# Hub scores in two steps, y split two steps sooner, four products of the second layer inside the attention's last steps, sums of y ordered at 5 slots per unpacking

## The chip, the cores and the metric

The kernel runs on one core of a Trainium2 chip. The metric is the device time of one execution in microseconds (us). Five engines run their own instruction lists side by side and wait for each other by semaphores: TensorE (PE, matrix products), VectorE (DVE), ScalarE (ACT), GpSimd (POOL, which here issues the gathers and scatters) and SyncE (SP, which here issues most plain transfers).

## The reference, cut to what matters

There are 8192 nodes with 128 features each and an 8192 by 8192 matrix of zeros and ones, `adj`, about one entry in a thousand set, with a few nodes (the first rows and columns) that have very many neighbours.

```
h  = relu(layernorm(x));  H = h @ W0.T + b0
e  = leaky_relu(adj * s + adj * r.T)           # s = H a_s, r = H a_r
x1 = x + softmax(where(adj > 0, e, -9e15)) @ H # attention over the neighbours
y  = relu(layernorm(x1)) @ W1
p  = relu(adj @ y + b1)                        # second layer
out = x1 + max over the neighbours of p        # per feature
```

Three stages follow from it: the attention that makes x1 and y, the second layer that makes p, and the maximum over gathered rows of p.

## The kernel before, in words

The 8192 rows are 64 tiles of 128. Tile 0 (the hub tile, nodes 0 to 127) has so many neighbours that it is done densely; the rows of the other 63 tiles are sorted by degree within four groups and cut into 63 ranked tiles q = 0..62, each with a fixed number of neighbour slots (`SLOTS`, from 41 down to 2). One gather instruction of POOL brings one slot: 128 rows of 512 bytes, one for each partition.

**The attention** goes in steps n. `STEP[q]` says in which step ranked tile q is worked on; the last one, q = 62, is at step 74, and steps run to 76. In a step ACT and DVE make the scores of that step's tiles, PE sums the scaled rows of the tiles of the step before (`sum_slots`, L1108), and the tiles of two steps before are normalized, turned by PE (`turn_rows`, L1130) and multiplied by W1 (`times_w1`, L1136); ACT writes the rows of y (`tile_rows`, L901). POOL's list is `gather_h(q)` (L699) for every q, and between them `scatter_y` (L709), which sends a tile's y to the table and waits for ACT's `tile_rows`; `BEHIND` says behind which gather each scatter stands. From q = 54 on, POOL meets scatters whose y is made only in that very step, so steps and gathers wait for each other in turn.

**The hub tile** is worked on in the same steps on DVE (`dense_scores`, L1522 to L1529, eight pieces of 1024 columns, two in each of the steps 64 to 67), then ACT (`dense_exponents`, L908, at the end of step 67), then PE and ACT in turn (`dense_transpose`, `dense_keep`, `dense_sum`, four pieces in each of the steps 68 to 71) and at step 72 `dense_close` and `dense_norm`. Its row of y is the one for which the splits wait.

**The second layer** for the first 28 tiles of rows is a dense product: 7 batches of 4 tiles, each with 8 blocks of words, so 56 products. For each product DVE unpacks bits into one of three buffers (`unpack`, L1580; number n waits until product n - 3 is done) and PE makes 24 matmuls of 128x512 (L1225). PE needs y as three bf16 parts: `split_y` (L1561 to L1567) makes them in 16 pieces that SP loads, pieces 0 to 11 as soon as the hub row and the tiles to 46 are stored, the last four when all of y is stored. In the kernel before, the splits stand in the steps from 73 on, two a step, with the first three unpackings between them, and all 56 products stand behind the last step.

For the other 36 ranked tiles (m = 0..35, 191 slots) POOL gathers rows of y (`gather_y`, L732), DVE sums the slots and makes p (`sum_rows`, L1499 and L1639 to L1643), and POOL scatters the result (`scatter_p`, L739). POOL may be at most four tiles ahead: the scatter of m - 3, which stands behind the gathers of m, waits for the sum of m - 3. DVE's order is written out: after unpacking n it does the sums of `sums_behind(n)`. An engine works its list strictly in order, so a sum that waits for its gathers holds up every later unpacking, and an unpacking that waits for PE holds up every later sum.

**The maximum** begins when all 56 products are counted (`s_bitsfree`), the last batch of p is stored and POOL's own scatters are done: POOL then gathers rows of p (L757, L773) for the rest of the run.

Of the kernel before, what the change touches and what calls it, by code (L numbers as in the profile page):

```python
# [12 lines left out]
D = 128  # L13
T = N // P
WORDS = 1024
PLANES = N // WORDS
BLOCKS = WORDS // P
# [38 lines left out]
DENSE_BATCHES = DENSE // BATCH  # L56
# [65 lines left out]
def gathered_by(slots):  # L122
# [7 lines left out]
Y_SLOTS = A_SLOTS[DENSE_FROM:]  # L130
# [20 lines left out]
BEHIND = [5, 6, 8, 8, 9, 11, 11, 12, 14, 14, 16, 16, 17, 17, 17, 17, 20, 21, 23, 24, 25, 26, 27, 27, 30, 30, 31,  # L151
    32, 33, 35, 35, 36, 38, 38, 40, 40, 41, 44, 44, 47, 47, 47, 47, 49, 49, 51, 51, 52, 53, 54, 56, 56, 58,
    58, 61, 61, 62, 62, 62, 62, 62, 62, 62]
HUB_SCORES, HUB_SUMS, HUB_NORM = T, T + 4, T + 8
LAST = max(STEP[-1] + 2, HUB_NORM + 1)
AT_STEP = {n: [q for q in range(NR) if STEP[q] == n] for n in range(-3, LAST + 1)}
SCATTER_BEHIND = {n: [q for q in range(NR) if BEHIND[q] == n] for n in range(NR)}
# [4 lines left out]
BLOCK_ORDER = [1, 2, 3, 4, 5, 0, 6, 7]  # L162
# [1 line left out]
SPLIT_LAST = {0: 46, 12: 62}  # L164
EARLY = 12

FIRST_BITS = [2, 4, 6]
LATER_SPLITS = {4: (12, 13), 5: (14, 15)}

TURN_P = 3  # L170
# [66 lines left out]

def sums_behind(step):

    return [m for m in range(len(Y_SLOTS)) if min((sum(Y_SLOTS[:m + 1]) + m + 8) * 9 // 32, DENSE_BATCHES * BLOCKS - 1) == step]  # L240

# [7 lines left out]
def build(nc, x, adj, W0, b0, a_s, a_r, W1, b1, out):  # L251
    ctx = ExitStack()
    with ctx:
# [198 lines left out]
        s_split = sem("s_split")  # L452
# [584 lines left out]
        def _(pe):  # L1037
# [6 lines left out]
            def pack(n):  # L1044
                if n >= 2:
                    pe.wait_ge(s_drained, n - 1)
                pe.wait_ge(s_a[n % 2], 16 * CHUNKS * (n // 2 + 1))
                for h in range(2):
                    rows = a_half[:, n % 2, h * 4 * WORDS:(h + 1) * 4 * WORDS, 1].rearrange(
                        "p (g k n) -> p g k n", k=PLANES, n=P)  # L1050
                    for k in range(PLANES):
                        last = pe.matmul(psV[n % 2][:, h * BANK:(h + 1) * BANK].rearrange("p (g n) -> p g n", n=P),  # L1052
                                         bit_ident[:, k, :], rows[:, :, k, :],
                                         start=(k == 0), stop=(k == PLANES - 1))
                last.then_inc(s_packed, 1)
# [77 lines left out]
            def times_w1(n):  # L1133
                pe.wait_ge(s_copied, TURNS[n] + 1)
                for q in AT_STEP[n - 2]:
                    last = pe.matmul(psT[:, 2 + q % 2, :], hT[0][:, q % BATCH, :], w1_sb[:], start=True, stop=True)  # L1136
                last.then_inc(s_times, 1)
# [21 lines left out]
            def dense_norm(l, t):  # L1159
# [2 lines left out]
                pe.wait_ge(s_hstep[l], t * 8 + 4)  # L1162
                pe.matmul(psV[0][:, D:2 * D], hub_nT, w1_sb[:], start=True, stop=True).then_inc(s_hstep[l], 1)

            pack(0)
            number_words(0)
            for n in range(LAST + 1):
                if n + 1 < T:
                    pack(n + 1)
                if n + 1 < T - 1:  # L1170
                    number_words(n + 1)
                for q in AT_STEP[n - 1]:
                    sum_slots(q)
                if n in TURNS:
                    turn_rows(n)
                for i in range(2):
                    if 2 <= n <= 9:
                        transpose_rows(2 * n - 4 + i)
                    if 3 <= n <= 10:
                        times_w0(2 * n - 6 + i)  # L1180
                if n in DENSE_STEP:
                    transpose_words(n)
                if n in TURNS:
                    times_w1(n)
                if n == 11:
                    mean_row()
                if n == 13:
                    pe.wait_ge(s_neutral, 1)
                    pe.transpose(psH[0][0:T, 0:P], rs_col[:, :, 0], ident[:]).then_inc(s_rT, 1)
                if n in ENDS:  # L1190
                    if n == ENDS[0]:
                        pe.wait_ge(s_rTsb, 1)
                    count_classes(ENDS.index(n))
                if HUB_SUMS <= n < HUB_NORM:
                    if n == HUB_SUMS:
                        pe.wait_ge(s_wt, DENSE)
                        pe.wait_ge(s_onehot, 4)
                    for c in range(4 * (n - HUB_SUMS), 4 * (n - HUB_SUMS) + 4):
                        dense_transpose(0, 0, c)
                        if c > 0:  # L1200
                            dense_sum(0, 0, c - 1)
                if n == HUB_NORM:
                    dense_sum(0, 0, BATCHES - 1)
                    dense_norm(0, 0)
# [10 lines left out]
            for c in range(DENSE_BATCHES):  # L1215
                if c >= 2:
                    pe.wait_ge(s_relu, c - 1)
                for i, b in enumerate(BLOCK_ORDER):
                    if c == 0:
                        pe.wait_ge(s_split, 2 * i + 2)  # L1220
                    pe.wait_ge(s_bits, c * BLOCKS + i + 1)
                    for k in range(PLANES):
                        at = (b * PLANES + k) * D
                        for part in range(3):
                            last = pe.matmul(psA[c % 2], y_part[part][:, at:at + D],  # L1225
                                             bit_rows[(c * BLOCKS + i) % 3][:, k, :],
                                             start=(i == 0 and k == 0 and part == 0),
                                             stop=(i == BLOCKS - 1 and k == PLANES - 1 and part == 2))
                    last.then_inc(s_bitsfree, 1)
                    if c > 0 and i == TURN_P:  # L1230
                        transpose_p(c - 1)
            transpose_p(DENSE_BATCHES - 1)
# [50 lines left out]
        def _(dve):  # L1283
# [228 lines left out]
            def dense_scores(l, t, c):  # L1512
                if c == 0:
                    if l == 0:
                        dve.wait_ge(s_hin[0], 32)
                        dve.wait_ge(s_a[1], 16 * CHUNKS * (T // 2))
                    else:
                        dve.wait_ge(s_hin[1], (t + 1) * 48)
                r = a_buf[:, 0, c * WORDS:(c + 1) * WORDS]
                a = a_buf[:, 1, c * WORDS:(c + 1) * WORDS]  # L1520
                s = rs_col[:, 0, 1:2] if l == 0 else rs_col[:, bass.ds(t, 1), 1]
                dve.tensor_scalar(V[:], r, s, None, ALU.add)  # L1522
                dve.drain()
                dve.scalar_tensor_tensor(V[:], V[:], ALPHA, V[:], ALU.mult, ALU.max)
                dve.tensor_scalar(r, a, 0.0, MASKED, ALU.is_equal, ALU.mult)
                dve.drain()
                dve.tensor_tensor(r, r, V[:], ALU.add)
                dve.drain()
                dve.reduce_max(hub_m[:, c:c + 1], r, axis=AX.X)  # L1529
                if c == PLANES - 1:  # L1530
                    dve.drain()
                    dve.reduce_max(hub_neg[:], hub_m[:], axis=AX.X)
                    dve.drain()
                    dve.tensor_scalar(hub_neg[:], hub_neg[:], -1.0, None, ALU.mult)
                    dve.drain().then_inc(s_hmax[l], 1)
# [50 lines left out]
            for n in range(LAST + 1):  # L1586
                if n < 8:
                    statistics(n)
                if n - 1 in ENDS:
                    rank_rows(ENDS.index(n - 1))  # L1590
                if n < T - 1:
                    extract(n)
                if n < 8:
                    shifts(n)
                if n == 10:
                    mean_column()
                if n == 12:
                    mean_row()
                if n in ENDS:
                    classify(ENDS.index(n))  # L1600
                for q in AT_STEP[n]:
                    scores(q)
                if n == STEP[-1]:
                    for g in range(2, NG):
                        lists = srec_u[g][:, :, LIST:]
                        dve.tensor_scalar(lists, lists, 2.0, None, ALU.mult)
                    dve.drain().then_inc(s_doubled, 1)
                for q in AT_STEP[n - 1]:
                    close(q)
                for q in AT_STEP[n] if n >= T else []:  # L1610
                    scale_rows(q)
                if n == T:
                    dve.memset(over_list, 0.0).then_inc(s_overmax, 1)
                if HUB_SCORES <= n < HUB_SUMS:
                    dense_scores(0, 0, 2 * (n - HUB_SCORES))
                    dense_scores(0, 0, 2 * (n - HUB_SCORES) + 1)
                if n == HUB_NORM:
                    dense_close(0, 0)
                for _ in range(SPLITS.get(n, 0)):
                    split_y(splits)  # L1620
                    splits += 1
                    if splits in FIRST_BITS:
                        unpack(FIRST_BITS.index(splits))
# [238 lines left out]
```

## Time and profile before

| what | value |
|---|---|
| median of 3 runs | 2609.76 us (2609.41 to 2613.0) |
| the profiled execution, its own time | 2615.97 us |
| its span | 2614.1 us |
| PE busy | 1287.7 us (49%) |
| DVE busy | 1496.0 us (57%) |
| ACT busy | 464.8 us (18%) |
| POOL busy | 1420.6 us (54%) |
| mean granted TensorE clock | 0.729 of full |

Times in the trace count from the start of the span. A row of a timeline has start, length, engine, line, operation, tiles and the number of instructions merged; in brackets stands the idle time of the engine before the row and what ended it. "issue" means that the profile shows nothing that the engine waited for, and "remote" that the release came from something which the profile cannot name. No engine is busy for more than 57% of the span, so the stages have to be read one by one. The second layer lies between about 1370 and 1762 us, the hub tile's work between 1181 and 1341 us.

### The profile page before, as it was taken

What the parts mean: (1) busy time and instruction counts of PE and PEld (TensorE: products, weight loads), DVE (VectorE), ACT (ScalarE), POOL (GpSimd) and SP (SyncE); (2) the same over time, 40 slices, a digit from 0 to 9 for tenths busy, and PEclk for the clock granted to TensorE, in tenths of its full rate; (3) what the DMA queues carried; (4) which work ended last, traced back from release to release, by engine and by line L of the source; (5) the groups of instructions that cost most, each with busy time, mean ns of one, the idle gap of its engine ahead of it and who ended that gap; (6) DMA issues with size and microseconds to landing.
All of it is one profiled execution on the core that took longest, in us unless ns stands there. A gap on an engine that the chain in (4) does not pass through costs nothing.

```text
span 2614.1 us, 18622 instructions
## 1 busy us (share of the span) xinstructions
PE 1287.7 (49%) x5093; PEld 674.4 (26%) x5093; DVE 1496.0 (57%) x3498; ACT 464.8 (18%) x1561; POOL 1420.6 (54%) x1465
## 2 busy tenths in 40 slices
PE   3765236555253645543455997851532212474047
PEld 1442024313041412333442442320111100232013
DVE  6988758866442625436245563444757754893234
ACT  1541135502121403452450000000000000000000
POOL 0002655561746563557536556367757775567763
PEclk8887567777675877765677998885776555697568
DMA  9999848787683979952342222114212321222221
GB/s 347 398 373 412 288 128 308 294 300 304 234 307 101 352 254 374 364 193 57 82 139 77 77 78 67 29 45 94 51 46 67 92 76 36 55 52 52 72 69 44
DMA packets 165882, 443.40 MB, mean 170 GB/s; under 512 B 32658, under 2 KB 95941, under 8 KB 132878
## 3 DMA queue, kind: packets, MB, share of 16 engines
q1 hardware_dynamic: 83102, 307.91, 30.8%
q0 software_dynamic: 49360, 108.63, 16.5%
q10 hardware_dynamic: 33312, 25.63, 3.2%
q8 instruction: 43, 0.70, 0.1%
q14 instruction: 65, 0.53, 0.1%
HBM read 404.00 MB, written 37.98 MB: 169 GB/s over the span
## 4 chain that ended last, share of the span: by engine, by line
another core or an unknown queue 23%; PE 22%; issue 15%; DVE 14%; POOL 11%; ACT 6%; DMA 6%; SPq 3%; ACTq 0%; DVEq 0%; POOLq 0%
PE psV L1225 10%; POOL ring L773 6%; POOL rec_all L773 4%; DMA a_buf<-in_adj 4%; PE psV L1052 3%; PE psH L1108 3%; ACT ring L865 2%; SPq L494 2%; PE psV L1246 2%; DVE a_buf L1691 1%; DVE trec L1499 1%; DVE a_buf L1694 1%; DVE V L1684 1%; DVE a_buf L1681 1%
## 5 line engine op out<-in xcount | busy, mean ns | idle before, releaser
L699 POOL DMA_INDIRECT ring<-h_table,srec x505 | 495.0, 980 | 286.3 <-issue 150.9
L1052 PE MATMUL psV<-a_buf,bit_ident 128*128 128x512 bf16 x1024 | 322.5, 481 | 210.2 <-DMA a_buf<-in_adj 145.4
L773 POOL DMA_INDIRECT rec_all<-p_table,srec x325 | 321.8, 990 | 185.2 <-issue 98.1
L1246 PE MATMUL psV<-a_buf,trec 128*128 128x512 f32 (+1 forms) x398 | 234.4, 744 | 249.0 <-issue 116.4
L1108 PE MATMUL psH<-ring,ident 128*128 128x128 f32 x1010 | 164.6, 327 | 146.5 <-issue 88.0
L1225 PE MATMUL psV<-rec_all,a_buf 128*128 128x512 bf16 x888 | 209.7, 389 | 51.5 <-issue 50.7
L1052 PEld LDWEIGHTS psV<-a_buf,bit_ident 128*128 128x128 bf16 x1024 | 116.6, 116 | 398.2 <-issue 296.1
L732 POOL DMA_INDIRECT ring<-y_table,srec x191 | 184.9, 968 | 60.9 <-issue 60.6
L1108 PEld LDWEIGHTS psH<-ring,ident 128*128 128x128 f32 x1010 | 156.7, 240 | 158.5 <-issue 148.4
L1246 PEld LDWEIGHTS psV<-a_buf,trec 128*128 128x128 f32 x398 | 94.1, 244 | 386.2 <-issue 232.4
L1246 PE MATMUL psH<-a_buf,trec 128*128 128x512 f32 x124 | 78.9, 770 | 216.0 <-DVE trec L1499 84.2
L773 POOL DMA_INDIRECT ring<-p_table,srec x154 | 150.3, 976 | 48.5 <-issue 46.7
L709 POOL DMA_INDIRECT y_table<-trec,srec x63 | 63.6, 1010 | 165.4 <-ACT trec L901 149.5
L1778 DVE TENSOR_SCALAR a_buf<-a_buf,bits 128x1024 f32<-128x1024 f32 (+1 forms) x146 | 97.7, 700 | 82.8 <-remote 61.3
L1225 PEld LDWEIGHTS psV<-rec_all,a_buf 128*128 128x128 bf16 x888 | 87.3, 99 | 169.4 <-issue 71.4
L865 ACT ACTIVATE ring<-ring,prob 128x128 f32<-128x128 f32 x423 | 129.0, 389 | 6.1 <-issue 4.7
L1580 DVE TENSOR_SCALAR rec_all<-a_buf 128x512 uint16<-128x512 uint16 x296 | 68.0, 300 | 105.6 <-remote 37.8
L1383 DVE MAX8 words<-psV 128x8 f32<-128x1024 f32 x63 | 77.0, 1222 | 74.7 <-remote 52.2
L1136 PE MATMUL psT<-w_sb,hT 128*128 128x128 f32 x126 | 34.8, 403 | 153.2 <-ACT hT L890 98.5
L1017 ACT ACTIVATE hn<-psV 128x512 f32<-128x512 f32 (+1 forms) x12 | 6.8, 587 | 571.4 <-PE psV L1246 452.0
L1225 PE MATMUL psV<-wbuf,a_buf 128*128 128x512 bf16 x456 | 105.4, 389 | 3.3 <-issue 2.6
L685 POOL DMA_INDIRECT records<-rec_all,rank x63 | 60.8, 965 | 81.5 <-DVE rank L1472 63.2
(258 smaller groups left out, 2299.2 us busy)
## 6 DMA issues: line engine op xcount, KB each, us to landing
a_buf<-in_adj SPq DMA_DIRECT2D x256, 1024.0 KB
ring<-h_table,srec POOLq DMA_INDIRECT x505
trec<-records ACTq DMA_DIRECT2D x63, 128.0 KB
packed<-wbuf ACTq DMA_DIRECT2D x28, 256.0 KB
a_buf<-packed SPq DMA_DIRECT2D x7, 1024.0 KB
rec_all<-p_table,srec POOLq DMA_INDIRECT x325
h_table<-stage POOLq DMA_DIRECT2D x16, 258.0 KB, 8.1
a_buf<-r_row SPq DMA_DIRECT2D x1, 4096.0 KB
```

The lines of the kernel that those rows point to most:

```text
L699: pool.indirect_dma_start(ring[:, A_AT[q] + j, :], None, h_table, bass.IndirectOffsetOnAxis(srec_u[g][:, i, LIST + j:LIST + j + 1], 0)).th ...
L709: pool.indirect_dma_start(y_table, bass.IndirectOffsetOnAxis(srec_u[g][:, i, ROW1:ROW1 + 1], 0), trec[:, q % RECORDS, :], None).then_inc(s ...
L732: pool.indirect_dma_start(ring[:, Y_AT[m] + j, 0:D], None, y_table.rearrange("n (two d) -> (n two) d", two=2), bass.IndirectOffsetOnAxis(s ...
L773: pool.indirect_dma_start(ring[:, at + j, 0:D] if at < RING else side[:, at - RING + j, :], None, p_table, bass.IndirectOffsetOnAxis(slot, ...
L865: act.activation(row, row, ACT.Copy, scale=prob[q % 2][:, j:j + 1])
L1052: last = pe.matmul(psV[n % 2][:, h * BANK:(h + 1) * BANK].rearrange("p (g n) -> p g n", n=P), bit_ident[:, k, :], rows[:, :, k, :], start= ...
L1108: pe.matmul(psH[q % 2][:, 0:D], ident[:], ring[:, A_AT[q] + j, 0:D], start=(j == 0), stop=False)
L1225: last = pe.matmul(psA[c % 2], y_part[part][:, at:at + D], bit_rows[(c * BLOCKS + i) % 3][:, k, :], start=(i == 0 and k == 0 and part == 0 ...
L1246: pe.matmul(psO[b % len(psO)][:, 0:width], results[:, n % RESULTS, :], hot[:, c % HOT, at:at + width], start=(ranked_tile(n) == FIRST[g]), ...
L1383: dve.max(words[:, 0:8], src).then_inc(s_own, 1)
L1580: last = dve.tensor_scalar(bit_rows[n % 3][:, k, :].bitcast(U16).rearrange("p (u n) -> p u n", n=P), words_in[c % 2][:, :, b * P:(b + 1) * ...
L1778: dve.tensor_scalar(hot[:, c % HOT, 0:width], hub_iota[:, 0:width], hot_row[:, hot_column(g, i, j):hot_column(g, i, j) + 1], None, ALU.is_ ...
```

## The change

- `HUB_SUMS` and `HUB_NORM` are two steps sooner (66 and 70); DVE makes four pieces of hub scores in each of the steps 64 and 65 in place of two in each of the steps 64 to 67. The exponents of the hub tile follow at the end of step 65 on ACT, its sums in the steps 66 to 69.
- The splits of y follow `HUB_NORM`, so they stand in the steps 71 to 76, two a step. Five unpackings in place of three stand between them (behind the splits 2, 4, 6, 10 and 12).
- The first four products of the second layer stand on PE at the end of the steps 73, 74, 75 and 76. The other 52 stand where all 56 stood.
- `sums_behind`: the sum of tile m stands behind unpacking (S + m + 24) // 5, where S is the number of slots up to and with tile m. Before, it was (S + m + 8) * 9 // 32. In both it is at most 55.

```diff
-HUB_SCORES, HUB_SUMS, HUB_NORM = T, T + 4, T + 8
+HUB_SCORES, HUB_SUMS, HUB_NORM = T, T + 2, T + 6
...
-FIRST_BITS = [2, 4, 6]
+FIRST_BITS = [2, 4, 6, 10, 12]
+PRODUCTS = {HUB_NORM + 3 + i: i for i in range(4)}
...
-    return [m for m in range(len(Y_SLOTS)) if min((sum(Y_SLOTS[:m + 1]) + m + 8) * 9 // 32, DENSE_BATCHES * BLOCKS - 1) == step]
+    return [m for m in range(len(Y_SLOTS)) if min((sum(Y_SLOTS[:m + 1]) + m + 24) // 5, DENSE_BATCHES * BLOCKS - 1) == step]
...
+            def product(c, i):
+                b = BLOCK_ORDER[i]
+                if c == 0:
+                    pe.wait_ge(s_split, 2 * i + 2)
+                pe.wait_ge(s_bits, c * BLOCKS + i + 1)
+                for k in range(PLANES):
+                    at = (b * PLANES + k) * D
+                    for part in range(3):
+                        last = pe.matmul(psA[c % 2], y_part[part][:, at:at + D],
...
+                last.then_inc(s_bitsfree, 1)
...
+                if n in PRODUCTS:
+                    product(0, PRODUCTS[n])
...
+                for i in range(BLOCKS):
+                    if c * BLOCKS + i >= len(PRODUCTS):
+                        product(c, i)
...
-                    dense_scores(0, 0, 2 * (n - HUB_SCORES))
-                    dense_scores(0, 0, 2 * (n - HUB_SCORES) + 1)
+                    for c in range(4 * (n - HUB_SCORES), 4 * (n - HUB_SCORES) + 4):
+                        dense_scores(0, 0, c)
```

## Rows read from the trace of the kernel before

**Rows 1.** The chain that ended last, second layer's end: start, length, what

```profile
1715.38 46.02 another core or an unknown queue
```

**Rows 2.** Timeline of PE in the second layer

```profile
1370.30 7.24 PE L1225 MATMUL psV<-wbuf,a_buf 128*128 128x512 bf16 x24 [0.72 <-ACT trec L901]
...
1397.55 0.38 PE L1225 MATMUL psV<-rec_all,a_buf 128*128 128x512 bf16 x1
...
1428.35 9.73 PE L1225 MATMUL psV<-rec_all,a_buf 128*128 128x512 bf16 x35 [0.81 <-issue]
...
1476.28 10.52 PE L1225 MATMUL psV<-rec_all,a_buf 128*128 128x512 bf16 x48
1486.64 5.34 PE L1225 MATMUL psV<-wbuf,a_buf 128*128 128x512 bf16 x24
...
1601.91 5.20 PE L1225 MATMUL psV<-rec_all,a_buf 128*128 128x512 bf16 x22
...
1646.67 5.61 PE L1225 MATMUL psV<-wbuf,a_buf 128*128 128x512 bf16 x24
...
1730.69 5.34 PE L1225 MATMUL psV<-rec_all,a_buf 128*128 128x512 bf16 x24
```

**Rows 3.** Stretches: length, busy (x count) of PE PEld DVE ACT POOL, clock, DMA

```profile
1470.00:1607.00 137.00, 136.87 (x642) 62.92 (x640) 80.48 (x272) 4.46 (x7) 78.92 (x81) 1.00 0.24 69
1607.00:1642.00 35.00, 9.71 (x19) 1.78 (x18) 3.27 (x12) 0.00 (x0) 23.98 (x26) 0.54 0.35 80
```

**Rows 4.** Timeline of POOL in the second layer

```profile
1374.13 1.09 POOL L732 DMA_INDIRECT ring<-y_table,srec  x1 [2.66 <-issue]
...
1422.51 0.94 POOL L732 DMA_INDIRECT ring<-y_table,srec  x1 [0.30 <-issue]
1435.47 0.99 POOL L739 DMA_INDIRECT p_table<-rec_all,srec  x1 [12.03 <-DVE rec_all L1643]
...
1637.65 0.94 POOL L732 DMA_INDIRECT ring<-y_table,srec  x1 [0.30 <-issue]
1663.76 0.98 POOL L739 DMA_INDIRECT p_table<-rec_all,srec  x1 [25.16 <-DVE rec_all L1643]
...
1756.11 1.07 POOL L739 DMA_INDIRECT p_table<-rec_all,srec  x1 [0.49 <-issue]
1761.46 0.98 POOL L750 IOTA a_buf<- 128x1024 int32 x1 [4.28 <-remote]
```

**Rows 5.** Waits in the second layer: us in total, times, longest

```profile
POOL p_table L739 <- DVE rec_all L1643: 99.3, 20, 25.2
```

**Rows 6.** Timeline of DVE in the second layer

```profile
1429.22 1.71 DVE L1580 TENSOR_SCALAR wbuf<-a_buf 128x512 uint16<-128x512 uint16 x8 [10.52 <-remote]
...
1644.75 1.71 DVE L1580 TENSOR_SCALAR rec_all<-a_buf 128x512 uint16<-128x512 uint16 x8 [23.39 <-remote]
```

**Rows 7.** The costliest groups of instructions: the gathers of y

```profile
L732 POOL DMA_INDIRECT ring<-y_table,srec x191 | 184.9, 968 | 60.9 <-issue 60.6
```

**Rows 8.** Timeline of POOL in the attention's last steps

```profile
1182.63 1.70 POOL L699 DMA_INDIRECT ring<-h_table,srec  x1 [0.30 <-issue]
...
1288.59 0.99 POOL L709 DMA_INDIRECT y_table<-trec,srec  x1 [14.87 <-ACT trec L901]
```

**Rows 9.** Timeline of DVE in the steps 64 and 65

```profile
1181.47 0.74 DVE L1522 TENSOR_SCALAR V<-a_buf,rs_col 128x1024 f32<-128x1024 f32 x1
...
1186.63 0.74 DVE L1522 TENSOR_SCALAR V<-a_buf,rs_col 128x1024 f32<-128x1024 f32 x1
...
1202.14 0.17 DVE L1484 SCALAR_TENSOR_TENSOR e_sc<-e_sc 128x15 f32<-128x15 f32 x1 [10.16 <-ACT e_sc L849]
```

**Rows 10.** Timeline of ACT: hub exponents, first rows of y of two steps

```profile
1248.02 1.15 ACT L908 ACTIVATE a_buf<-a_buf,hub_neg 128x1024 f32<-128x1024 f32 x1 [12.23 <-DVEq L1535]
...
1333.43 0.37 ACT L901 ACTIVATE rec_all<-psT,t_rstd 128x128 f32<-128x128 f32 x1 [0.84 <-PE psT L1136]
...
1345.91 0.37 ACT L901 ACTIVATE rec_all<-psT,t_rstd 128x128 f32<-128x128 f32 x1 [0.80 <-PE psT L1136]
```

More of the change, by code:

```diff
@@ L1163, in dense_norm @@
                 pe.matmul(psV[0][:, D:2 * D], hub_nT, w1_sb[:], start=True, stop=True).then_inc(s_hstep[l], 1)
+            def product(c, i):
[7 more added lines that the diff above has]
+                        last = pe.matmul(psA[c % 2], y_part[part][:, at:at + D],
+                                         bit_rows[(c * BLOCKS + i) % 3][:, k, :],
+                                         start=(i == 0 and k == 0 and part == 0),
+                                         stop=(i == BLOCKS - 1 and k == PLANES - 1 and part == 2))
+                last.then_inc(s_bitsfree, 1)
             pack(0)
@@ L1217, in _ @@
                     pe.wait_ge(s_relu, c - 1)
[L1218 to L1229, printed above, removed]
+                for i in range(BLOCKS):
+                    if c * BLOCKS + i >= len(PRODUCTS):
+                        product(c, i)
                     if c > 0 and i == TURN_P:
```

## The prediction

> **What bounds the kernel now.** I read the chain of waits first, then the waits and the timelines of the second layer, engine by engine. The chain ends that layer with 46.02 us that it cannot name [rows 1]; the timelines name them. POOL, PE and DVE share this layer, and the maximum behind it begins when the last product is counted: POOL's first instruction behind that count starts at 1761.46 [rows 4].
>
> PE's own pace is 10.36 us for two products (1476.28 to 1486.64 [rows 2]), so 5.18 us each; 56 of them are 290.1 us. From 1370.30 to 1761.4 it takes 391.1 us. Where are the other 101? In three places. At 1397.55 the matmuls, until then back to back, come singly; the run goes on at 1428.35, and 13 matmuls took 30.8 us in place of 2.8: 28 us. The 48 matmuls that start at 1601.91 should end at 1612.3, and the next product starts at 1646.67: 34.4 us. The last product is issued at 1730.69 and should be done at 1736.0, but is counted at 1761.4: 25.4 us [rows 2, 4]. That is 87.8 us; the rest is a slow beginning and small gaps. Between 1470 and 1607 PE is busy for 136.87 of 137 us at a granted clock of 1.00 (2.4 GHz); between 1607 and 1642 for 9.71 of 35, and the clock falls to 0.54, almost wholly 1.2 GHz, behind the pause and not ahead of it [rows 3].
>
> What stands beside the three places is POOL. A gather costs 0.94 + 0.30 = 1.25 us, a scatter 1.29 [rows 4]. POOL issues without a pause from 1374.13 to 1423.5, up to 1638.6, and up to 1757.2, and each time PE is released some 4 us after the last issue: 1428.35, about 1642, 1761.4 [rows 2, 4]. In the good stretch POOL is busy for only 78.92 of 137 us [rows 3], because the scatter behind each tile waits for DVE's sum: 99.3 us in 20 waits [rows 5]. So I read: when gathers follow each other unbroken for some 10 to 15 us (1374 to about 1388), PE's completions come several times slower, until POOL pauses. DVE suffers it as waits for the release of a buffer, 10.52 and 23.39 us [rows 6], and POOL is stopped at last by DVE, 12.03 and 25.16 us [rows 4]. The trace shows the coincidence three times, not its cause.
>
> **The sums' order.** Before, a sum's place advances one unpacking for 32/9 = 3.56 units (slots plus tiles), which POOL issues in 3.56 x 1.25 = 4.5 us, less than PE's 5.18: PE sets the pace and POOL waits a little at every tile, which is the pause that keeps PE free. After it is 5 units, 6.3 us of POOL, more than 5.18: DVE's list now waits for gathers, and POOL is stopped only when PE is already slow. Two costs follow.
>
> First, POOL's time. 191 gathers [rows 7] are 238.8 us and 36 scatters 46.4, together 285.2. A run lasts 10 to 15 us until PE slows and then as long as the tiles it may be ahead: three tiles of about 6 slots, 3 x (6 x 1.25 + 1.29) = 26 us; so about 38 us a run, 7.5 runs, 7 stops. A stop ends 4 us after the last issue, plus one product (5.18), an unpacking (1.71) and part of a sum: 11 to 12 us, near the 12.03 seen [rows 4, 6]. I take 7 x 11.5 = 80 us, against 99.3 before. Ends: 7 x 8 = 56, and 7 x 15 = 105.
>
> Second, the tail. The last sums stand behind unpackings 48, 48, 49 and 50, and the unpackings 51 to 55 only behind them. These four tiles need few gathers (3 to 4 issues, 4 to 5 us each), so PE has 7 products before it when the last sum is done: 7 x 5.18 = 36.3 us with no gathers beside them. Before, all unpackings were issued by then and POOL's last work lay beside PE's (1757.2 and 1761.4). The ends are 5 products (26) and 7 products with the first two at 1.2 GHz, priced by the first row of PE, 7.24 [rows 2]: 40.
>
> **The four products.** They take 4 x 5.18 = 20.7 us from PE's list behind the steps. In the steps 73 to 76 each costs 5.18 to 7.24 us behind `times_w1` and in front of the next step's sums; there the step waits on ACT and DVE anyway, DVE having the same two splits a step as before, and an unpacking of 1.71 in some [rows 6]. I count +2 us for the end of y and a finished fourth product about 8 us behind it, where before the second was then ending: a lead of 10 us for PE. It buys nothing once the sums wait for gathers, since from then on POOL sets the pace. Ends for the end of y: -6 (all hidden) and +20 (all four at 7.24 on the path, less 9).
>
> **Hub scores.** One piece is 5.16 us (1181.47 to 1186.63 [rows 9]). Two more in step 64 fill the 10.16 us in which DVE waits for a gather [rows 9]: free. Two more in step 65 delay step 66 on DVE, and ACT then holds the exponents (8 x 1.15 = 9.2 us [rows 10]) in step 65, so step 66's scores come some 20 us later. For that the block in step 67 is gone, 12.23 us of waiting [rows 10] and the same 9.2. POOL goes on gathering and meets the late y at the scatters near 1255; before, it met its wait, 14.87 us, at 1288.59 [rows 8]. I expect the steps to be level again by then, within 5 us. The hub's last chain moves from step 72 to step 70, where a gather is awaited anyway; before, rows of y came 12.5 us apart there (1333.43 to 1345.91 [rows 10]), and about 6 us of that can go. The four products take them back. SP's loads for the splits stand behind the hub's row in both kernels and come two steps sooner; the last four splits still wait for the last scatter, and DVE, now free sooner, waits for them about those 6 us while PE is still behind it: nothing in the sum.
>
> A gather issued while DVE scores the hub takes 1.70 us [rows 8] in place of 0.94: 16 pieces of such instructions before and after, so POOL loses the same, sooner.
>
> **The sum.** Gathers of y begin at 1374.1 + 2 = 1376. POOL ends at 1376 + 285 + 80 = 1741; the last sum is done about 1740; the products end at 1740 + 36.3 = 1776.6, against 1761.4: +15. The maximum behind it moves as a whole. The profiled execution would take 2616 + 15 = 2631; it lies 6.2 above the median, so the median becomes 2609.8 + 15 = 2625. The ends of the terms, not all at once, give 2600 to 2650.
>
> **A rule that speaks against it.** The Trainium skill, SBUF — State Buffer, section Who interferes with whom, says that DMA never contends with a compute engine and that PE and ACT never wait on anyone. By that rule the three places would not be POOL's doing. The trace differs: three unbroken runs, three slow stretches of PE, each released behind the run's end [rows 2, 4]. What the rule would give here is the first rival.
>
> **The rivals.** (1) PE's slow stretches are not tied to the gathers and cost the same 87.8 us. Then PE is the bound and the four products count: fifth product from about 1380, 52 x 5.18 = 269.4, + 87.8 + 2.6 for six turns of p, 1740: -21.6, so 2588. For it: the chain runs over PE's line here. Against: the coincidence. (2) The slow stretches vanish, since PE now waits between products: 1376 + 285 + 2 + 36.3 = 1699, -62, 2548. Against: DVE's work slows POOL hardly, a gather costs 0.94 to 1.09 us whatever DVE does [rows 4], so its runs stay unbroken. (3) Slower by another place: the 20 us by which step 66 is late on ACT are not made up, because gathers and steps hold each other from there; it decides if POOL's wait at a scatter begins before 1255. Then all lies 20 us later: 2645. (4) Lead and tail cancel and the time stays.
>
> **How the numbers follow.** Forecast 0.58 (its own range 2605 to 2650), rival 1 0.16, rival 2 0.09, rival 3 0.12, rival 4 0.05. A measurement here tells about 0.2%, 5 us, from no change. The forecast's case splits into 0.46 slower, 0.08 same, 0.04 faster; with rivals 1 and 2 faster is 0.29, with rival 4 same is 0.13, with rival 3 slower is 0.58. The range 2580 to 2650 leaves out rival 2, a part of rival 1 and the far end of 3.
>
> **What would show it.** Right: POOL's waits at the scatters of p are fewer and longer, 8 to 15 us each, some 80 in all; six or more slow stretches of PE; POOL's last scatter 30 to 40 us ahead of the last product; DVE waiting for gathers in front of sums from the first tiles on; end of y within 1365 to 1380. Wrong: PE at 5.18 us a product through unbroken runs (then rival 2), slow stretches without runs (rival 1), an end of y past 1385 (rival 3).

## The result and the profile after

The changed kernel took 2623.56 us against 2610.58 (medians of 12 runs each): ratio 1.005, 95% interval 1.0033 to 1.0068, so 13 us slower. The forecast was 2625 from 2609.8. The profiled execution took 2628.9, span 2627.1. The maximum stage moved as a whole: from the first instruction behind the last product to the end it is 2614.1 - 1761.46 = 852.6 us before [rows 4] and 2627.1 - 1774.73 = 852.4 after. All of the difference lies ahead of it.

POOL in the second layer, timeline after (start, length, engine, line, operation, count; in brackets the idle time before and what ended it); it answers to [rows 4]:

```profile
1367.36 1.03 POOL L733 DMA_INDIRECT ring<-y_table,srec  x1 [2.62 <-issue]
...
1425.63 0.94 POOL L733 DMA_INDIRECT ring<-y_table,srec  x1 [0.30 <-issue]
1438.49 0.99 POOL L740 DMA_INDIRECT p_table<-rec_all,srec  x1 [11.92 <-DVE rec_all L1651]
...
1461.97 0.99 POOL L740 DMA_INDIRECT p_table<-rec_all,srec  x1 [4.63 <-DVE rec_all L1651]
...
1736.10 0.96 POOL L740 DMA_INDIRECT p_table<-rec_all,srec  x1 [3.17 <-DVE rec_all L1651]
1774.73 0.98 POOL L751 IOTA a_buf<- 128x1024 int32 x1 [37.67 <-PE psV L1174]
```

The last row is the tail: POOL is done at 1737.06 and PE works on for 37.67 us. Before, POOL ended at 1757.2 and PE 4 us behind it: POOL now ends 20 us sooner and the stage 13 us later.

PE in the same stretch, after; it answers to [rows 2]:

```profile
1362.99 5.34 PE L1174 MATMUL psV<-wbuf,a_buf 128*128 128x512 bf16 x24 [0.49 <-DVE wbuf L1588]
1369.25 5.34 PE L1174 MATMUL psV<-rec_all,a_buf 128*128 128x512 bf16 x24 [0.92 <-DVE rec_all L1588]
...
1383.05 5.34 PE L1174 MATMUL psV<-wbuf,a_buf 128*128 128x512 bf16 x24 [1.20 <-issue]
1388.22 1.03 PE L1174 MATMUL psV<-rec_all,a_buf 128*128 128x512 bf16 x4
1389.96 0.38 PE L1174 MATMUL psV<-rec_all,a_buf 128*128 128x512 bf16 x1 [0.71 <-issue]
...
1406.76 0.58 PE L1174 MATMUL psV<-rec_all,a_buf 128*128 128x512 bf16 x1 [2.21 <-issue]
...
1430.56 10.33 PE L1174 MATMUL psV<-rec_all,a_buf 128*128 128x512 bf16 x28 [1.51 <-issue]
...
1459.72 4.27 PE L1174 MATMUL psV<-wbuf,a_buf 128*128 128x512 bf16 x19 [0.34 <-issue]
1463.83 10.52 PE L1174 MATMUL psV<-rec_all,a_buf 128*128 128x512 bf16 x48
1474.19 4.75 PE L1174 MATMUL psV<-wbuf,a_buf 128*128 128x512 bf16 x21
1479.78 0.38 PE L1174 MATMUL psV<-wbuf,a_buf 128*128 128x512 bf16 x1 [0.83 <-issue]
```

The first run of gathers, 1367.36 to 1426.6, has its slow stretch from 1389 to 1430: one matmul in 2.1 to 2.8 us in place of 0.22. The fourth early product ends at 1368.3 and the fifth starts at 1369.25, where before the first started at 1370.30: PE has a lead of about four products. From 1369.25 to 1774.73 are 405.5 us; 52 products of 5.18 and six turns of p of 0.44 are 272. So PE loses 133 us, against 391.1 - 290.1 - 2.6 = 98 before. The lead of 21 us is eaten by 35 us more of loss.

Waits in the second layer (engine, line, for whom: us in total, times, longest). After:

```profile
POOL p_table L740 <- DVE rec_all L1651: 85.1, 13, 12.3
DVE rec_all L1588 <- PE psV L1174: 85.5, 13, 39.3
DVE wbuf L1588 <- PE psV L1174: 56.1, 8, 36.5
DVE squares L1507 <- DMA ring<-y_table,srec: 5.2, 1, 5.2
PE psV L1174 <- issue: 94.8, 68, 2.4
PE psV L1174 <- DVE rec_all L1588: 0.9, 1, 0.9
```

and the lines of before that the fourth and fifth answer to:

```profile
DVE squares L1499 <- DMA ring<-y_table,srec: 16.0, 6, 3.6
PE psV L1225 <- issue: 53.3, 31, 2.9
```

PE waits for DVE for under 1 us there; most of what it loses stands as "issue", idle time with no named cause, 94.8 us against 53.3. DVE waits for PE, POOL for DVE.

### The profile page after: what moved, and what is told of

It is laid out like the page before. It is cut to its first block, busy times and chain, and to the rows that moved or that the text cites. A ratio compares the mean times of both kernels' runs of the same rounds, so it can differ in the third digit from the quotient of the medians.

```text
span 2627.1 us, 18622 instructions
## 1 busy us (share of the span) xinstructions
PE 1285.4 (49%) x5093; PEld 658.4 (25%) x5093; DVE 1493.4 (57%) x3498; ACT 464.4 (18%) x1561; POOL 1418.6 (54%) x1465
## 4 chain that ended last, share of the span: by engine, by line
PE 22%; another core or an unknown queue 19%; DVE 18%; issue 14%; POOL 10%; DMA 8%; ACT 4%; SPq 3%; ACTq 0%; DVEq 0%; POOLq 0%
PE psV L1174 12%; DMA a_buf<-in_adj 7%; POOL ring L774 6%; POOL rec_all L774 4%; PE psV L1053 3%; PE psH L1109 3%; ACT ring L866 2%; SPq L495 2%; PE psV L1254 2%; DVE trec L1507 1%; DVE a_buf L1702 1%; DVE a_buf L1699 1%; DVE a_buf L1689 1%; DVE V L1398 1%
## 5 line engine op out<-in xcount | busy, mean ns | idle before, releaser
L1174 PE MATMUL psV<-rec_all,a_buf 128*128 128x512 bf16 x888 | 224.7, 402 | 86.8 <-issue 84.6
L1109 PE MATMUL psH<-ring,ident 128*128 128x128 f32 x1010 | 158.6, 319 | 124.3 <-remote 53.9
```

The lines of the kernel that those rows point to most:

```text
L1109: pe.matmul(psH[q % 2][:, 0:D], ident[:], ring[:, A_AT[q] + j, 0:D], start=(j == 0), stop=False)
L1174: last = pe.matmul(psA[c % 2], y_part[part][:, at:at + D], bit_rows[(c * BLOCKS + i) % 3][:, k, :], start=(i == 0 and k == 0 and part == 0 ...
```

## Which part of the change costs

The order of the sums was undone alone, done alone, and the hub's part was done alone.

```diff
-    ... min((sum(Y_SLOTS[:m + 1]) + m + 24) // 5, ...)
+    ... min((sum(Y_SLOTS[:m + 1]) + m + 8) * 9 // 32, ...)
```

> The changed kernel with the sums of y in their old order; hub moves and the four early products stay. Theory (runs): a stretch of gathers that POOL issues without a pause slows PE from about 18 us after its start until POOL pauses; the new order lets POOL go on sooner, its runs grow, and PE's slow time with them (131 us after, 101 before). With the old order the slow time should be near 100 us again, POOL's end near 1750 (6.7 us sooner than before, as its first gather is), and the kernel 5 to 20 us under the one before, so 2590 to 2605. Rival (the early products or the hub cost the time): it stays some 13 us over the one before, about 2623.

Measured: 2609.70 us against 2617.03 for the kernel before beside it, ratio 0.997 (0.9951 to 0.9989). Its waits in the stage, and then the row of POOL's timeline that ends it:

```profile
POOL p_table L740 <- DVE rec_all L1651: 88.0, 19, 12.6
PE psV L1174 <- issue: 57.2, 35, 2.2
```

```profile
1753.09 0.98 POOL L751 IOTA a_buf<- 128x1024 int32 x1 [4.57 <-remote]
```

PE's "issue" is back at 57.2 us and the tail at 4.57.

The opposite edit, the new order in the kernel before:

> The kernel before with the new order of the sums alone. Theory (runs): 15 to 25 us slower than before, 2625 to 2635, PE's slow time about 130 us. Rival (the order alone is neutral, the mixture with the early products costs): within 5 us of before.

Measured: 2646.99, ratio 1.0111 (1.0089 to 1.0133): 30 us slower, beyond what was expected. Waits, and the row that ends the stage:

```profile
POOL p_table L739 <- DVE rec_all L1643: 103.3, 12, 21.1
PE psV L1225 <- issue: 91.4, 72, 4.3
```

```profile
1798.03 0.98 POOL L750 IOTA a_buf<- 128x1024 int32 x1 [36.24 <-PE psV L1225]
```

The same tail of 36 us without any early product: the new order alone makes the loss. The rest of the change takes back 30 - 13 = 17 us of it.

The hub's part alone (the `HUB_` line and the four pieces a step):

> The kernel before with the hub's scores, sums and row two steps sooner alone; three unpackings among the splits, no early product, old sums. The first gather of y starts some 4 to 7 us sooner, and the kernel is 0 to 7 us faster. Rival (the prediction's third, the hub delays step 66 for good): 15 to 20 us slower.

Measured: 2608.66, ratio 0.9973 (0.9951 to 0.9996), some 8 us faster, a little past the expected end. Step 66 is not late for good, so the prediction's third rival is out. With the old order the early products add nothing to it: 2609.70 with them, 2608.66 without. How much sooner y is can't be read from single profiles: the first gather of y stands at 1374.13 in the kernel before and at 1362.78 in a variant of it below that differs only behind that point.

## Why a run of gathers costs PE its pace

**Is it the runs?** POOL was made to wait for what it had gathered after every 8 gathers.

```diff
                 for j in range(k):
+                    done = sum(Y_SLOTS[:m]) + j
+                    if done and done % 8 == 0:
+                        if j > 0:
+                            pool.wait_ge(s_rows[m % BUFS], Y_COUNT[m] - 16 * (k - j))
+                        else:
+                            pool.wait_ge(s_rows[(m - 1) % BUFS], Y_COUNT[m - 1])
                     pool.indirect_dma_start(
```

> The changed kernel, but POOL waits after every 8 gathers of y until they have landed (24 pauses of some 3 us). Theory (runs): with runs of 10 us no slow stretch of PE is left; POOL then takes 285 + 24 x 3 = 357 us less the waits for sums, which mostly go, so it ends near 1725 at the latest, and the products some 30 us behind it: 10 to 40 us faster than the changed kernel, 2585 to 2613. Rival (PE's slow stretches are its own): they stay, the pauses come on top, and the kernel is 30 us or more slower than the changed one.

Measured: 2607.83, ratio 0.9964 (0.9946 to 0.9982), so 22 us under the changed kernel by the two ratios. The theory's time came, its "no slow stretch" did not: between 1510 and 1617 matmuls come singly in many short places. Waits, and the row that ends the stage:

```profile
POOL ring L739 <- DMA ring<-y_table,srec: 39.1, 20, 3.1
PE psV L1180 <- issue: 54.4, 63, 4.3
```

```profile
1757.61 0.98 POOL L757 IOTA a_buf<- 128x1024 int32 x1 [36.02 <-remote]
```

A wait of 39.1 / 20 = 2 us breaks the long stretches, gives back a part, and leaves the tail of 36 us, which belongs to the order. Adding waits to the engine that was to be fed faster made the kernel faster: the runs are what PE suffers from. What the same waits do without the tail is the version that beats both kernels, below.

**Bytes or number?** Each gather brought 8 bytes a row in place of 512.

```diff
-                        ring[:, Y_AT[m] + j, 0:D], None, y_table.rearrange("n (two d) -> (n two) d", two=2),
+                        ring[:, Y_AT[m] + j, 0:2], None, y_table.rearrange("n (r two) -> (n r) two", two=2),
```

> The changed kernel, each gather of y bringing 2 columns of 128 (8 bytes a row from another place, so the sums are of other data). If it is the number of gathers that slows PE, the slow stretches stay, matmuls 2.1 to 2.8 us apart about 18 us after a run's start, and the time is within 10 us of the changed kernel. If it is the bytes, PE goes at 5.18 us a product throughout and the kernel is 50 to 100 us faster.

Measured: 2628.74 in one run, and the slow stretch as it was (timeline of PE):

```profile
1407.38 0.58 PE L1174 MATMUL psV<-rec_all,a_buf 128*128 128x512 bf16 x1 [2.21 <-issue]
1410.18 0.58 PE L1174 MATMUL psV<-rec_all,a_buf 128*128 128x512 bf16 x1 [2.22 <-issue]
```

A 64th of the bytes changes nothing. It is not their bytes; what is left is the gathers themselves, or the 128 rows that each of them still brings.

**A matmul's data or its instruction?** Each matmul was cut into two of 256 columns.

```diff
-                        last = pe.matmul(psA[c % 2], y_part[part][:, at:at + D],
-                                         bit_rows[(c * BLOCKS + i) % 3][:, k, :],
+                        for half in (slice(0, BANK // 2), slice(BANK // 2, BANK)):
+                            last = pe.matmul(psA[c % 2][:, half], y_part[part][:, at:at + D],
+                                             bit_rows[(c * BLOCKS + i) % 3][:, k, half],
...
```

> The changed kernel with each matmul of the second layer in two halves of 256 columns, 48 to a product. If in a slow stretch each instruction of PE is what is held, the matmuls stay 2.1 to 2.8 us apart there, a product costs twice the excess, and a slow stretch begins sooner than 18 us into a run if a store of instructions runs dry; some 40 us or more slower. If the data of a matmul are held, the distances halve (1.1 to 1.4 us), a slow stretch begins as before, and the kernel is slower only by what the extra weight loads cost.

Measured: 2664.04 in one run, 40 us over the changed kernel. One run of gathers, from POOL's timeline its first issue behind a wait:

```profile
1512.39 0.98 POOL L740 DMA_INDIRECT p_table<-rec_all,srec  x1 [7.52 <-DVE rec_all L1652]
```

Beside it PE, and ahead of that a row from the deep of the first slow stretch:

```profile
1417.11 0.37 PE L1175 MATMUL psV<-wbuf,a_buf 128*128 128x256 bf16 x1 [2.43 <-issue]
...
1506.95 7.01 PE L1175 MATMUL psV<-rec_all,a_buf 128*128 128x256 bf16 x52 [0.60 <-issue]
1513.80 5.40 PE L1175 MATMUL psV<-wbuf,a_buf 128*128 128x256 bf16 x48
1519.04 2.80 PE L1175 MATMUL psV<-rec_all,a_buf 128*128 128x256 bf16 x22
1522.29 0.50 PE L1175 MATMUL psV<-rec_all,a_buf 128*128 128x256 bf16 x3 [0.45 <-issue]
```

At full pace 48 halves take 5.40 us, as 24 whole ones take 5.34. In the deep of a slow stretch (first row) a half comes after 2.43 + 0.37 = 2.8 us, as a whole one does. And the slow stretch begins sooner: 22 halves from 1519.04 end at 1521.8, 9.5 us into the run, while in the changed kernel the run that begins at 1461.97 lets PE go to 1479.0, 17 us. Counted in matmuls the two agree: some 13 of the 52, 48 and 22, so 83 halves; after, 9 of the 19 before 1463.83, 48 and 21, so 78 whole ones. Counted up to the first gap of over 0.6 us between two starts, the nine long runs of the changed kernel give 77 to 85, and those of halves 71 to 84 but for two, 93 and 108. So PE begins about 80 matmuls, each with its weight load, after gathers begin, whatever their size, and then they come singly.

**Short of instructions, or not counted?** It could be a store of instructions that is not refilled while gathers follow each other. The trace speaks against it: what is late is the count of matmuls that it already shows at full pace. In the changed kernel the 24 matmuls of product 6 (counted from 0) stand from 1383.05 to 1388.39, but DVE's unpacking 9, which waits for that product, starts 45 us later:

```profile
1433.43 1.70 DVE L1588 TENSOR_SCALAR wbuf<-a_buf 128x512 uint16<-128x512 uint16 x8 [36.55 <-PE psV L1174]
```

The third slow place of the kernel before is of the same kind: its last 24 matmuls stand from 1730.69 to 1736.03 [rows 2], and POOL, which waits for their count, goes on at 1761.46 [rows 4]. In seven of the versions every product can be told apart in the trace: the kernel before, the changed one, the new order alone, the hub alone, 8 bytes a row, and the waits in the kernel before and with the old order. Whenever DVE waits there for a late count, PE has begun at most 31 matmuls (with at most 32 weight loads) behind the product in question, and in each of the seven it comes to 30 or 31. Of halves it is 31 too: product 3 ends at 1367.89, and the unpacking that waits for it starts here:

```profile
1377.86 1.79 DVE L1589 TENSOR_SCALAR rec_all<-a_buf 128x512 uint16<-128x512 uint16 x8 [1.52 <-remote]
```

So PE seems to run ahead of its counts by 31 matmuls at most, and to go on singly as they are counted; the 80 would be these and the ones counted until then. Whether the work itself or only its count is late, and what in a run of gathers holds it, no run here shows.

**POOL busy, or POOL gathering?** The gathers of y were left out for memsets of the same slots, 8 and then 21 to a slot (the counts in DVE's and the last stage's waits changed with them).

```diff
-                    pool.indirect_dma_start(
-                        ring[:, Y_AT[m] + j, 0:D], None, ...).then_inc(s_rows[m % BUFS], 16)
+                    for r in range(8):
+                        pool.memset(ring[:, Y_AT[m] + j, 16 * r:16 * r + 16], 1.0).then_inc(s_c1, 1)
```

> The changed kernel with each gather of y left out and eight small memsets of the same slot by POOL in its place (so the sums are of constants; the scatters stay). Theory (the gathers slow PE): no slow stretch of PE is left, its 52 products behind the fifth take near 272 us, the products end near 1645 and the kernel is 100 to 130 us faster. Rival (POOL's being busy, or PE itself): slow stretches stay where POOL works without a pause.

> The changed kernel with each gather of y left out and 21 small memsets of the same slot by POOL in its place, so that POOL is busy as long as with a gather (about 1.2 us; the sums are of constants). Theory (it is the gathers): PE has no slow stretch though POOL works without a pause; the time is near that with eight memsets, 2508, plus what POOL then holds up, under 2570. Rival (POOL's being busy without a pause slows PE): slow stretches as in the changed kernel, about 2620.

Measured: 2507.51 and 2551.74, one run each. With eight, PE goes at 5.18 us a product from 1388.82 on but for one wait of 1.3 us, and the stage ends at 1652.48 (1645 was expected). POOL's first row with eight, then with 21 a row of POOL's timeline and one of PE's waits from 1365 to 1420:

```profile
1370.70 16.82 POOL L734 MEMSET ring<- 128x16 f32 x312 [2.38 <-DMA y_table<-trec,srec]
```

```profile
1372.26 26.75 POOL L734 MEMSET ring<- 128x6 f32 x819 [1.93 <-DMA y_table<-trec,srec]
```

```profile
PE psV L1173 <- DVE rec_all L1587: 26.6, 1, 26.6
```

With 21, an unpacking of DVE beside the memsets took 27.50 us in place of 1.70, PE waited 26.6 us for it just during POOL's one long run, and no later run is longer than 12.7 us. With eight, POOL's first run is unbroken for 16.8 us with PE at work beside it, and each of the 56 counts comes at most 0.02 us behind its last matmul, also at 1380.98 within that run and at 1387.85, right at its end. Among gathers, product 5 of the changed kernel ends 14.5 us into the run and is counted 13 us late. So without gathers PE keeps its pace, and POOL's mere activity did not hold it in a run of 17 us; longer runs of it stay open.

## The version that beats both

The old order and the waits together, on the changed kernel:

> The changed kernel with the old order of the sums and POOL's wait for landing after every 8 gathers of y, the two edits that each gained alone (13 to 16 us on the changed kernel). Theory (runs): with the unpackings no longer behind the last sums, the tail of 36 us after POOL's end goes, POOL ends near 1722 as with the pauses alone, and the products within 15 us behind it: 10 to 25 us faster than either alone, 2585 to 2600. Rival (both edits gain the same microseconds): about 2608.

Measured: 2553.45 against 2610.05, ratio 0.9771 (0.9743 to 0.9799): 57 us faster than the kernel before, far more than the 7 and 9 us that each gave alone, and beyond the 2585 to 2600 expected. POOL's timeline at one of the waits and at the end of the stage; the waits; and the stage as one window (length, busy us and count of PE, PEld, DVE, ACT, POOL, clock, DMA share, GB/s):

```profile
1379.75 0.97 POOL L739 DMA_INDIRECT ring<-y_table,srec  x1 [1.74 <-DMA ring<-y_table,srec]
...
1705.53 0.99 POOL L757 IOTA a_buf<- 128x1024 int32 x1
```

```profile
POOL ring L739 <- DMA ring<-y_table,srec: 39.9, 20, 3.5
POOL p_table L746 <- DVE rec_all L1657: 7.8, 5, 2.7
PE psV L1180 <- issue: 14.1, 22, 1.5
```

```profile
1369.00:1706.00 337.00, 281.89 (x1276) 125.07 (x1276) 181.08 (x574) 9.00 (x14) 220.46 (x227) 0.94 0.28 74
```

POOL's waits for sums fall from 85.1 to 7.8 us, since PE, and so DVE, are never far behind; in their place stand 20 waits for landing, 39.9 us. The granted clock of the stage is 0.94 of full, against 0.84 over the stage of the changed kernel (1369 to 1775) and 0.87 over that of the one before (1370 to 1762): PE pauses less. PE is done 30 us ahead of the end (its last 24 matmuls stand from 1669.85 to 1675.19), so the stage now ends with POOL's own list. Neither edit could show this alone: with the new order the tail remained, with the old one the runs.

The waits alone, in the kernel before:

> The kernel before with POOL's wait for landing after every 8 gathers of y, and nothing else. Theory (runs): PE's three slow stretches shrink as in the changed kernel with the old sums and the same waits (31 us of gaps left), POOL ends near 1374 + 338 = 1712, and the kernel gains some 45 to 50 us: about 2565, 5 to 12 us behind that combination, which has the sooner y. Rival (the early products are needed for the gain): half of it or less, above 2580.

Measured: 2568.17 against 2611.37, ratio 0.9828 (0.9794 to 0.9862), stage end at 1712.06 as expected. So the waits make most of the gain. The hub's part and the early products, worth 7 us with the old order and no waits, are worth some 15 here (0.9828 against 0.9771; the intervals just meet).

Are fewer waits better?

> The changed kernel with the old sums and POOL's wait for landing after every 12 gathers of y in place of 8. A run is then 15 to 17 us, still under the 17 to 21 us at which PE slowed. If only the length of a run counts, slow stretches stay away and with 8 fewer waits the kernel is 0 to 10 us faster than with 8, about 2545 to 2553. If a short wait gives back only a part of what a run took, slow stretches come back and it is 15 to 45 us slower than with 8, about 2570 to 2600.

Measured: 2587.23, ratio 0.9906 (0.987 to 0.9941), 34 us worse than with 8. Its profile, of the fastest of its executions (2573.93), still shows it, on POOL and on PE:

```profile
1417.84 0.95 POOL L739 DMA_INDIRECT ring<-y_table,srec  x1 [1.76 <-DMA ring<-y_table,srec]
```

```profile
1448.06 1.44 PE L1180 MATMUL psV<-rec_all,a_buf 128*128 128x512 bf16 x3 [2.22 <-issue]
1450.89 0.58 PE L1180 MATMUL psV<-rec_all,a_buf 128*128 128x512 bf16 x1 [1.39 <-issue]
```

No run up to there is longer than 15.2 us, yet PE slows from 1421 to 1458, behind three such runs with waits of 2 to 3 us between. Not the length of one run decides but the balance: a run takes, a wait gives back a part.

The same waits in the attention:

> The changed kernel with the old sums, POOL's wait after every 8 gathers of y, and the same wait after every 8 gathers of h in the attention, where the matmuls come singly in several stretches too. Theory: if PE's slow stretches hold the attention up, 10 to 40 us faster than without the waits there, 2515 to 2545. Rival (the attention is held by its gathers and by other engines): 62 more waits of 1.8 us on POOL, of which up to 110 us show: 2560 to 2660.

Measured: 2595.36, ratio 0.9939 (0.9915 to 0.9964), 42 us worse than without them. POOL's waits in the attention, and its first gather of y:

```profile
POOL ring L706 <- DMA ring<-h_table,srec: 230.0, 57, 10.4
```

```profile
1391.18 1.03 POOL L745 DMA_INDIRECT ring<-y_table,srec  x1 [2.62 <-issue]
```

57 waits of 4 us each; the gathers of y begin at 1391.18 in place of 1367.88, 23 of the 42 us. Another 13 lie in the second layer, 350.7 us in place of 337.7 by these two profiles, though nothing in it was changed. In the attention the waits cost more than PE's slow stretches there could give back.

## Why the prediction came out, step by step

- **What bounds the kernel.** The reading that unbroken gathers slow PE was right and is now shown by the waits, which remove most of it, and by the memsets. The prediction spoke of PE's completions, and it is their counts that are late. Its onset was put at 10 to 15 us, though its own rows have it at 1397.55, 23 us behind 1374.13; it is some 80 matmuls, 17 us in the run shown. The rule of the Trainium skill cited there (SBUF — State Buffer, Who interferes with whom) does not carry over to these stretches as far as "never wait on anyone" goes: PE does wait. Nothing in these runs says that the data paths meet, since a 64th of the bytes made no difference. The Trainium skill, Runtime: NRT & Kernel Launch, section Instruction fetch mechanics, says that an engine's instructions come in blocks of 256 while the one before is executed, and that this is mostly hidden. About 80 matmuls with 80 loads are no such block, and the matmuls whose counts are late had already begun, so a late fetch does not explain those counts.
- **The sums' order.** Loss of POOL's time: 80 us forecast, 85.1 measured. But not in 7 stops of 11.5 us: in 13, three of them over 9 us. The working's reason, that DVE's list would wait for gathers, failed: it waits once, 5.2 us, less than the 16.0 before, and the sign that the prediction named for it did not come. The half of the sentence that held is the other one: at 5 units, 6.25 us of POOL, an unpacking frees more gathers than POOL can issue while PE keeps its pace, so POOL is stopped only by a slow PE; that reading fits the rows and was not tested by itself.
- **The tail.** 36.3 us forecast, 37.67 measured, and 36.24 and 36.02 in the two variants with that order.
- **The four products.** A lead of 10 us was forecast; it is four whole products, 21 us, as the fourth ends at 1368.3 and not 8 us behind the first gather. "It buys nothing" was true with the old order and wrong with the new: the kernel with the new order alone is 17 us behind the full change, 8 of which are the hub's by its own run, and POOL's waits are 103.3 us without the lead and 85.1 with it.
- **The hub.** Level again, as forecast; y +2 us was the wrong side, the hub's part gains 8 us. The 20 us by which step 66 comes late did not remain.
- **The sum.** POOL's end 1741, measured 1737.06; products' end 1776.6, measured 1774.73. Part of that closeness is luck: in this profile the gathers of y began 8.6 us sooner than the sum had them, and POOL's waits were 5 us longer.
- **Rivals.** The first (slow stretches of PE's own) is out by the waits; the second (they vanish) by PE's 133 lost us; the third by the hub alone; the fourth by the interval.

## What to carry to other kernels

When an engine idles for "issue" and its instructions come singly, look at what another engine does without a pause at that time, and read the coincidence several times before trusting it. Compare also the end of its last matmul with the start of whoever waits for the count: here they lie up to 45 us apart. Feeding the gathering engine faster can make the stage slower: here a wait of 2 us after every 8 gathers was worth 43 us, and an order that let gathers run on cost 30. Test edits together that remove different bounds of one stage, since each alone (7 and 9 us under the kernel before) showed a fraction of the 57 of both.

## What the runs showed of the hardware

While indirect gathers are issued every 1.25 us, PE's finished products are counted late, up to 45 us here, and PE begins at most 31 matmuls behind a product that is not counted. From about 80 matmuls after such a run begins they come 2.1 to 2.8 us apart in place of 0.22, whatever their columns (512 or 256) and whatever the bytes of the gathers (512 or 8 a row). In the runs shown the onset lies 17 us in with 512 columns and 9.5 us with 256. Waits of 2 us after every 8 gathers nearly keep it away with the old order of the sums; with the new order, or after 12 gathers, they do not.
